# A two-layer graph network: destination order in blocks of 128 nodes, 440 tiles in place of 464, with three bf16 tables for the look-ups and four gather buffers

## The edit

The order by destination gets blocks of 128 nodes (25 of them), so that 440 tiles (55 groups) hold it; `by_src` keeps its 464. A one-hot row now has 128 nodes, so both look-ups by destination take three matmuls of 128 rows per tile, with three bf16 tables, in place of one of 128 and one of 64 rows. Layer 1 gathers into four buffers, and its last chunk has 5 groups. Loops over pairs of groups get an odd group behind them where they need it. The number of windows stays at 78. The diff, cut to its core:

```diff
+def wide_base_vector(nc, dve, E, H, link, T0, blk):
+
+    dve.wait_ge(H.done, 1)
+    link(nc.vector.tensor_copy(H.c[:, 0], H.ps[:, :]))
+    link(nc.vector.tensor_tensor_scan(H.c[:, 1], E.ones[0:B, 0:B], H.c[:, 0], 0.0, ALU.mult, ALU.add))
+    nc.vector.tensor_copy(H.nt[:, 0:1], H.c[:, 1, B - 1:B]).then_inc(H.s_nt, 1)
+    link(nc.vector.tensor_tensor(H.c[:, 2], H.c[:, 1], H.c[:, 0], ALU.subtract))
+    dve.wait_ge(H.s_first, 1)
+    link(nc.vector.tensor_scalar(H.nt[:, 1:2], H.psb[:, 0:1], float(P - 1), None, ALU.add))
+    link(nc.vector.tensor_copy(H.i[:, 0:1], H.nt[:, 1:2]))
+    link(nc.vector.tensor_scalar(H.i[:, 1:2], H.i[:, 0:1], 7, None, ALU.arith_shift_right))
+    nc.vector.tensor_copy(H.nt[:, 2:3], H.i[:, 1:2]).then_inc(H.s_nt, 1)
+    dve.wait_ge(H.s_first, 2)
+    link(nc.vector.tensor_scalar(H.nt[:, 3:4], H.psb[:, 2:3], 0.5, None, ALU.mult))
+    link(nc.vector.tensor_scalar(H.nt[:, 0:1], H.psb[:, 2:3], P / 2, None, ALU.mult))
+    link(nc.vector.tensor_tensor(H.nt[:, 3:4], H.nt[:, 3:4], H.nt[:, 2:3], ALU.add))
+    link(nc.vector.tensor_tensor(H.nt[:, 0:1], H.psb[:, 1:2], H.nt[:, 0:1], ALU.add))
+    nc.vector.tensor_scalar(H.M[:, 0:E.ND], E.iota[0:B, 0:E.ND], H.nt[:, 3:4], None, ALU.is_ge).then_inc(H.s_M, 1)
+    link(nc.vector.tensor_scalar(T0, H.c[:, 2], H.nt[:, 0:1], None, ALU.add))
+    dve.wait_ge(H.s_blk, 1)
+    link(nc.vector.tensor_scalar(blk, H.psb[0:1, 0:E.ND], 0.5, float(E.NB2 - 1), ALU.mult, ALU.min))
+
+
+def wide_base_tensor(nc, pe, E, H):
+    inpair, prev, after = (m[:, :, :].rearrange("p q r -> p (q r)") for m in (E.inpair, E.prev, E.pairafter))
+    pe.wait_ge(H.s_nt, 1)
+    nc.tensor.matmul(H.psb[:, 0:1], inpair, H.nt[:, 0:1], start=True, stop=True)
+    nc.tensor.matmul(H.psb[:, 1:2], prev, H.nt[:, 0:1], start=True, stop=True).then_inc(H.s_first, 1)
+    pe.wait_ge(H.s_nt, 2)
+    nc.tensor.matmul(H.psb[:, 2:3], after, H.nt[:, 2:3], start=True, stop=True).then_inc(H.s_first, 1)
+    pe.wait_ge(H.s_M, 1)
+    nc.tensor.matmul(H.psb[0:1, 0:E.ND], E.ones[0:B, 0:1], H.M[:, 0:E.ND], start=True, stop=True).then_inc(H.s_blk, 1)
+
...
+        self.hT1 = sb("t_hT1", [B, P], F32)
...
+    nc.tensor.matmul(T.ps[:, 0:2 * B], T.hT1[:, :], T.WKV[:, :], start=True, stop=True)
     for j in (0, 1):
-        lhs = T.hT2[:, j].rearrange("p k c -> p (k c)")
-        nc.tensor.matmul(T.ps[:, j, 0:2 * B], lhs, T.WKV[:, :], start=True, stop=True)
-        last = nc.tensor.matmul(T.ps[:, j, 2 * B:], lhs, T.WQ[:, :], start=True, stop=True)
...
 def tables_scalar_second(nc, act, E, T, it):
 
     act.wait_ge(T.s_rest, it + 2)
-    two = bass.ds(it * 2, 2)
-    nc.scalar.activation(T.t2[:, :, :], T.rest[0:B], ACT.Copy).then_inc(T.s_t2, 1)
-    nc.scalar.activation(E.kvA[B:P, two, :], T.rest[B:P, :, 0:2 * B], ACT.Copy)
-    nc.scalar.activation(E.qA[B:P, two, :], T.rest[B:P, :, 2 * B:], ACT.Copy).then_inc(T.s_t2, 1)
+    nc.scalar.activation(E.kv[:, bass.ds(it, 1), 1, :], T.rest[:, None, 0:2 * B], ACT.Copy)
+    nc.scalar.activation(T.t2[:, :], T.rest[0:B, 2 * B:], ACT.Copy).then_inc(T.s_t2, 1)
+    nc.scalar.activation(E.qA[B:P, bass.ds(it * 2, 2), :], query_part(T.rest[B:P]), ACT.Copy).then_inc(T.s_t2, 1)
 
 
...
                 rank_tensor_start(nc, pe, E, R, E.T0S[:, :])
+                def looked_up(it, par, blocks):
+                    def tables():
+                        pe.wait_ge(s_ohDT, nth(it, par, 1))
+                        pe.wait_ge(s_pay, nth(it, par, 1))
+                        for j in range(GS):
+                            for k in range(3):
+                                last = nc.tensor.matmul(psKV[:, j], ohDT[:, par, j], E.kv[:, bass.ds(blocks[j], 1), k, :],
+                                                        start=(j % 4 == 0 and k == 0), stop=(j % 4 == 3 and k == 2))
+                        last.then_inc(s_kv, 1)
+
+                    rank_tensor_group(nc, pe, E, R, it, par, tables)
+
                 with pe.Fori(0, n) as it:
...
-                            for j in range(GS):
-                                nc.tensor.matmul(psKV[:, j], ohDT[:, par, j], E.kvA[:, bass.ds(blocks[par * GS + j], 1), :],
-                                                 start=(j % 4 == 0), stop=False)
-                            for j in range(GS):
-                                last = nc.tensor.matmul(psKV[:, j], ohDT[0:B, par, j],
-                                                        E.kvC[:, bass.ds(blocks[par * GS + j], 1), :], start=False, stop=(j % 4 == 3))
-                            last.then_inc(s_kv, 1)
...
-CHUNKS = (16, 14, 12, 8, 8)
+CHUNKS = (16, 14, 12, 8, 5)
 
 
 def phase_layer1(nc, E, sem):
 
 
-    NT, H, W, V = E.NT, 8, E.RH, B + 1
+    NT, H, W, V = E.ND, 8, E.RH, B + 1
...
-        g = tmp("g", [P, 2, GS, W])
+        GB = 4
+        g = tmp("g", [P, GB, GS, W])
         el = tmp("el", [P, NT, H])
         lg = tmp("lg", [P, NT, H])
...
-        erA = tmp("erA", [P, E.NB, H], BF16)
-        erC = tmp("erC", [B, E.NB, H], BF16)
-        er1 = tmp("er1", [P, E.NB, H])
-        er2 = tmp("er2", [P, E.NB, H], BF16)
+        er = tmp("er", [P, 3, E.NB2, H], BF16)
+        er1 = tmp("er1", [P, E.NB2, H])
...
-        s_line, s_g, s_st = ([sem(f"y_{n}{k}") for k in (0, 1)] for n in ("line", "g", "st"))
+        s_line = [sem(f"y_line{k}") for k in (0, 1)]
+        s_g, s_st = ([sem(f"y_{n}{k}") for k in range(GB)] for n in ("g", "st"))
...
-                    par = i % 2
-                    if i >= 2:
-                        pool.wait_ge(s_el, i - 1)
-                        pool.wait_ge(s_st[par], 16 * (i // 2))
+                    par = i % GB
+                    if i >= GB:
+                        pool.wait_ge(s_el, i - GB + 1)
...
                     for j in range(GS):
-                        nc.tensor.matmul(out[:, j], ohT[:, par, j], erA[:, bass.ds(blocks[j], 1), :], start=(j == 0), stop=False)
-                    for j in range(GS):
-                        last_ = nc.tensor.matmul(out[:, j], ohT[0:B, par, j], erC[:, bass.ds(blocks[j], 1), :], start=False,
-                                                 stop=(j == GS - 1))
+                        for k in range(3):
+                            last_ = nc.tensor.matmul(out[:, j], ohT[:, par, j], er[:, k, bass.ds(blocks[j], 1), :],
+                                                     start=(j == 0 and k == 0), stop=(j == GS - 1 and k == 2))
                     last_.then_inc(s_er, 1)
...
-                    nc.vector.tensor_scalar(ohT[:, par], line[:, par], E.lane[:, 0:1], None, ALU.is_equal).then_inc(s_ohT, 1)
+                    nc.vector.tensor_scalar(ohT[:, par], line[:, par], E.lane128[:, 0:1], None, ALU.is_equal).then_inc(s_ohT, 1)
...
-                link(nc.vector.tensor_copy(erA[:, :, :], ps))
-                link(nc.vector.tensor_tensor(er1[:, :, :], ps, erA[:, :, :], ALU.subtract))
-                link(nc.vector.tensor_copy(er2[:, :, :], er1[:, :, :]))
-                nc.vector.tensor_copy(erA[B:P], er2[B:P])
-                nc.vector.tensor_tensor(erC[:, :, :], er1[0:B], er2[0:B], ALU.subtract).then_inc(s_erA, 1)
+                ps = psX[0][:, 0:E.NB2 * H].rearrange("p (b h) -> p b h", h=H)
+                link(nc.vector.tensor_copy(er[:, 0], ps))
+                link(nc.vector.tensor_tensor(er1[:, :, :], ps, er[:, 0], ALU.subtract))
+                link(nc.vector.tensor_copy(er[:, 1], er1[:, :, :]))
+                nc.vector.tensor_tensor(er[:, 2], er1[:, :, :], er[:, 1], ALU.subtract).then_inc(s_erA, 1)
...
-                base_vector(nc, dve, E, H, link, E.T0D[:, :], E.blkD[:, :])
+                wide_base_vector(nc, dve, E, H, link, E.T0D[:, :], E.blkD[:, :])
...
-    NT, NT0 = E.NT, E.NT0
+    NT, NT0 = E.ND, E.NT0
...
+    E.NB2 = -(-E.NB // 2)
+    E.ND = -(-((E.NT0 * P + E.NB2 * (P - 1)) // P) // GS) * GS
     E.NK = E.NB * (B // BK)
-    E.NW = -(-(E.NT0 + E.NK) // (2 * WIN)) * 2
+    E.NW = -(-(E.NT0 + E.NB2 * (P // BK)) // (2 * WIN)) * 2
     E.NPX = (E.NW + 1) * WIN
-    sdt = nc.dram_tensor("by_dst", (P, E.NT * E.RD), F32, kind="Internal").ap()
+    sdt = nc.dram_tensor("by_dst", (P, E.ND * E.RD), F32, kind="Internal").ap()
...
-            E.kvA = E.U[:, at:at + NB2 * B].bitcast(BF16).rearrange("p (b c) -> p b c", c=2 * B)
-            E.kvC = E.U[0:B, at + NB2 * B:at + 2 * NB2 * B].bitcast(BF16).rearrange("p (b c) -> p b c", c=2 * B)
+            E.kv = E.U[:, at:at + E.NB2 * 3 * B].bitcast(BF16).rearrange("p (b k c) -> p b k c", k=3, c=2 * B)
```

More of the change, by code:

```diff
@@ L100, in masks @@
     E.lane = sb("lane", [P, 1], F32)
+    E.lane128 = sb("lane128", [P, 1], F32)
+    E.shift = sb("shift", [B, P], F32)
+    E.inpair = sb("inpair", [B, B // 2, 2], F32)
+    E.prev = sb("prev", [B, B // 2, 2], F32)
+    E.pairafter = sb("pairafter", [B, B // 2, 2], F32)
     E.iotab = sb("iotab", [P, B], BF16)
@@ L442, in pairs_vector_masks @@
     link(nc.vector.tensor_copy(Q.f[:, 1:3], Q.i[:, 2:4]))
-    link(nc.vector.tensor_scalar(first, first, float(E.NT - 1), None, ALU.min))
```

(87 more changed lines are left out.)

109 lines of the change are left out of this document (67 added, 42 removed).

## The program it belongs to

```python
# layer 0: row, col = src, dst
W_k = ssp(edge_attr @ wk1_w + wk1_b) @ wk2_w + wk2_b
keys_j = W_k[:, None, :] * h_keys[col] @ wkl_w + wkl_b
qk = jnp.sum(h_queries[row] * keys_j, -1) / jnp.sqrt(jnp.float32(DK))
alpha = segment_softmax(qk, row)
W_v = ssp(edge_attr @ wv1_w + wv1_b) @ wv2_w + wv2_b
msg_j = alpha[:, :, None] * (W_v[:, None, :] * h_values[col] @ wvl_w + wvl_b)
aggr = segment_sum(msg_j, row)
# layer 1: 8 heads, batch norm and a 64-1024-64 network behind it
e = jax.nn.leaky_relu(el[src] + er[dst], NEG_SLOPE)
alpha = segment_softmax(e, dst)
rst = segment_sum(alpha[:, :, None] * feat[src], dst)
```

## The kernel as it stood

| what | us |
|---|---|
| time, median of 3 (lowest, highest) | 3256.42 (3252.98, 3258.24) |
| the profiled execution, time and span | 3248.01, 3246.3 |
| first sort, scatters to `by_dst` (416), first and last start | 233.7 to 766.8 |
| second sort, scatters to `by_src` (464), first and last start | 832.1 to 1441.6 |
| layer 0's logits, first load of `by_src` | 1447.1 |
| layer 1, gathers of `table1` (464), first and last start | 2052.5 to 2684.2 |
| layer 1, one-hots for `er` (60 of them), first and last start | 2055.9 to 2239.7 |
| layer 1, first chunk's softmax begins | 2256.3 |
| layer 1, last chunk's softmax begins | 2695.0 |
| last matmul of the window sums | 2853.9 |

### One profiled run, no edit

How to read it: one execution, slowest core, us unless ns; L and a number is a source line. 1 busy time by engine, 2 the same in 40 slices (tenths; PEclk the granted TensorE clock), 3 DMA queues, 4 the chain that set the end, 5 groups by cost and what they waited for, 6 DMA issues and landing times. The chain is left out here.

```text
span 3246.3 us, 48948 instructions
## 1 busy us (share of the span) xinstructions
PE 2138.6 (66%) x13480; PEld 1430.2 (44%) x13481; DVE 1757.5 (54%) x3765; ACT 564.3 (17%) x1223; POOL 1356.8 (42%) x1373
## 2 busy tenths in 40 slices
PE   7757666761777777747746562564736554978996
PEld 3444344441444444426636432453625444864333
DVE  5667666663666656648866536224644665643001
ACT  4513333330211111113300010000000000011221
POOL 2117777773577777750000000577677760000000
PEclk9975555555555555555558755555555555579997
DMA  9951111112333333325507400454323342210000
GB/s 142 279 140 41 38 40 39 40 40 109 108 99 98 97 98 95 97 71 163 165 21 262 132 0 0 110 145 106 102 69 106 91 78 44 66 39 1 0 0 10
DMA packets 146349, 274.12 MB, mean 84 GB/s; under 512 B 51919, under 2 KB 58848, under 8 KB 146172
## 3 DMA queue, kind: packets, MB, share of 16 engines
q1 hardware_dynamic: 84828, 164.84, 17.4%
q0 software_dynamic: 52608, 91.35, 12.5%
q10 hardware_dynamic: 8864, 17.36, 1.4%
HBM read 180.08 MB, written 96.50 MB: 85 GB/s over the span
## 5 line engine op out<-in xcount | busy, mean ns | idle before, releaser
L1519 POOL DMA_INDIRECT y_g<-table,srcI x464 | 459.1, 989 | 391.1 <-POOLq L2576 220.3
L834 POOL DMA_INDIRECT by_src<-payS,RS_row x464 | 461.3, 994 | 213.5 <-issue 142.1
L2511 POOL DMA_INDIRECT by_dst<-payD,RD_row x416 | 402.3, 967 | 191.2 <-issue 129.9
L1618 PE MATMUL y_ps<-rows,y_val 128*128 x1248 | 285.7, 420 | 63.6 <-DVE y_val L1751 57.9
L1618 PEld LDWEIGHTS y_ps<-rows,y_val 128*128 128x128 f32 x1248 | 272.0, 330 | 98.9 <-issue 98.9
L1751 DVE SCALAR_TENSOR_TENSOR y_val<-y_nodes,keyD,y_lg 128x128 f32 x624 | 172.3, 346 | 105.4 <-issue 105.4
L1951 PE MATMUL d_ps<-d_hn,d_w1T 128*128 128x448 f32 x448 | 183.6, 556 | 17.8 <-ACT d_hn L1996 17.8
L1282 POOL MEMSET n_sel<- 68x64 f32 x1 | 0.1, 148 | 389.1 <-POOLq L1136 389.1
L192 PE MATMUL RS_psP<-RS_ohlo,RS_ohhi 128*128 128x512 f16 x472 | 123.0, 441 | 43.0 <-DVE RS_ohlo L179 43.0
L775 PE MATMUL psKV<-scratch,ohDT 128*128 x464 | 71.7, 286 | 106.7 <-DVE payS L816 106.7
L2041 DVE TENSOR_SCALAR acc<-d_psY,d_c 64x448 f32 x7 | 4.7, 676 | 239.7 <-PE d_psY L1899 239.7
(11 more groups left out here) (547 smaller groups left out, 4590.7 us busy)
## 6 DMA issues: line engine op xcount, KB each, us to landing
by_src<-unset POOLq DMA_DIRECT2D x8, 3770.0 KB
l_rows<-by_src SPq DMA_DIRECT2D x58, 520.0 KB, 3.3
a_rows<-by_src SPq DMA_DIRECT2D x58, 520.0 KB, 4.5
rows<-by_dst_h SPq DMA_DIRECT2D x78, 292.0 KB
by_dst_h<-y_g ACTq DMA_DIRECT2D x58, 292.0 KB, 2.9
RS_line<-line_src SPq DMA_DIRECT2D x60, 256.0 KB, 3.3
lineD<-line_dst SPq DMA_DIRECT2D x60, 256.0 KB, 3.4
y_line<-line_dst SPq DMA_DIRECT2D x60, 256.0 KB, 3.3
```

Of the source, the lines that this page charges most:

```text
L834: nc.gpsimd.indirect_dma_start(out=E.ss_rows, out_offset=bass.IndirectOffsetOnAxis(ap=R.row[:, par, j:j + 1], axis=0), in_=pay[:, par, j, ...
L1519: nc.gpsimd.indirect_dma_start(out=g[:, par, j, :], out_offset=None, in_=E.table1, in_offset=bass.IndirectOffsetOnAxis(ap=E.srcI[:, i * GS ...
L1618: nc.tensor.matmul(psA[u][:, bass.ds(at[WIN + j], 1), 0:V], val[:, u, j], rows[:, u, bass.ds(at[j], 1), 0:V], start=False, stop=False)
L2511: nc.gpsimd.indirect_dma_start(out=E.sd_rows, out_offset=bass.IndirectOffsetOnAxis(ap=R.row[:, par, j:j + 1], axis=0), in_=pay[:, par, j, ...
```

## Forecast, written ahead of the run

The order by destination feeds the second sort and layer 1, and in neither is its length alone the bound. From 3256 us, -22 us for the sort and -14 us for layer 1 gave 3220 us, range 3192 to 3252 us.

## On the chip

Change in run time: -0.62%.

The changed kernel takes 3232.8 us (median of 4; 3231.14 to 3235.96) against 3256.73 us in the same runs: a ratio of 0.9938, 95% interval 0.9926 to 0.995, so 16 to 24 us less. The profiled executions took 3248.01 us before and 3231.14 us after (spans 3246.3 and 3229.2).

The account below looks back on a forecast made before the run.

Parts of the forecast that it names:

- -22 us for this sort: Second sort: 55 groups at 10.7 us make 588 us in place of 610, not the 31 us three groups are worth.
- -14 us for layer 1: Layer 1: sum of +50 for er's look-up, -47 and -14 for waits, -3 for the smaller last chunk.
- the choice of 10.7 us: Second sort: time per group, taken from 10.5 to 10.8 us for the loop through VectorE and TensorE.
- forecast +50 us: Layer 1's er look-up: eight more matmuls lengthen each group to 4.25 us; 234 us in place of 184.
- forecast -64 us: Layer 1 after the first chunk starts: -47 us y_el waits, -14 us exponential waits, -3 us smaller last chunk.
- The gathers ... end near 2640: Layer 1: gathers, three groups fewer and with more buffers, end near 2640 in place of 2684.
- the 46.6 us of waits that were to vanish: Layer 1: VectorE's 46.6 us of waiting for y_el goes away as the gathers end earlier.
- 14 us less were forecast: Layer 1: some 14 us of the 17.4 us of waits for ScalarE's exponential go away.
- The forecast's way to a slower kernel: Layer 1: gather waits stay, er's 50 us meet only 3 us against them, 3281 us; slower by over 0.2%: 0.11.

## Review

### Why the prediction was right in its direction and total, and wrong in two terms

The forecast was 3220 us (3192 to 3252); 3232.8 us was measured, against 3256.7 us before. The gain came from the second sort. Of the forecast's two terms, -22 us for this sort and -14 us for layer 1, the first was too small a gain by 6 us, and the second came out with the wrong sign, at +6 us. The two errors have opposite signs and cancel in part; that is luck, and the total owes it some of its nearness.

**The main cause.** The second sort scatters its rows with GpSimd, which took 10.4 to 10.5 us per group of eight on the mean in all eight kernels measured, and it has 55 groups in place of 58. First to last scatter fell from 609.5 to 574.9 us. With the order by destination put back to 464 tiles alone it took 609.8 us again, at a granted clock of 0.71, and the kernel 3300 us.

**The sort, forecast -22 us, measured -28 us.** The forecast let eight more matmuls lengthen the loop of VectorE and TensorE from 9.4 to between 10.5 and 10.8 us and took 10.7. The matmuls cost 1.1 us as forecast (3.31 us against 2.22), and the loop came out level with GpSimd, as forecast: its steps were 10.4 to 10.5 us in the first 15 groups, where it set the pace, and 10.3 us on the mean behind them, where GpSimd did. With the third matmul left out, the scatters took 576.9 us against 574.9. The step that failed is the choice of 10.7 us; the lower end of the forecast's own interval, 9.4 + 1.1 = 10.5 us, would have given 578 us, 3 us from what was measured.

The higher clock has a small part in it. TensorE was granted 0.69 of full speed on average there, 0.50 before. In the first 15 groups the 16 matmuls between the look-up and VectorE's next step (RS_psL) took 1.01 us a group, nearly as before (1.04 us), though the clock averaged 0.74 from 840 to 980 us; from group 16 on they took 0.65 to 0.89 us in most groups, at an average of 0.67 from 980 to 1370 us. With the third matmul of the look-up left out RS_psL took 1.01 us in every group, at an average of 0.64. So what counts is on which matmuls the upper level, 2.4 GHz, falls. In the changed kernel it fell on RS_psL hardly before GpSimd led, and there it shortened the loop by up to 0.4 us a group.

The scatters alone gave 34.6 us; 7.1 us of it went where no term of the forecast looked, between the last scatter and the next stage (5.5 to 12.7 us). It is the DRAIN with which GpSimd closes the stage: 8.56 us in the five kernels with 55 groups, 1.37 us in the three with 58. The former have an odd group of straight code behind GpSimd's loop; why its DRAIN takes longer then isn't shown.

**The look-up of er, forecast +50 us, measured +50 us.** Its one-hots span 234.1 us in place of 183.8, and chunk 0 starts 49 us later from the first gather. The way of reasoning held: a group waits for the copy of the one before it, so TensorE's eight matmuls add their full 1.0 us (3.13 us for 24, 2.11 us for 16). With the eight left out, and er so less precise, the kernel took 3190.5 us. The forecast gave the third matmul of 128 rows the price of those before, though one of those had 64 rows. The Trainium skill, "TensorE: Matmul & The Clock Gate", section "LDWEIGHTS (loading the stationary operand)", says that a weight load's time goes by its columns and not by its rows. The trace agrees: 105 ns for 128x128 and 102 ns for 64x128 before.

**What layer 1 gives back, forecast -64 us, measured -43 us.** This is the step that failed, "The gathers ... end near 2640", from which the waits for y_el (ScalarE's copies of el out of the gathered rows) were to vanish. From chunk 0's start to the last add it took 598 us before and 555 us after. From the first gather's start to the last one's it took 617.5 us, where the forecast's 2640 us means 587.5 and the kernel before had 631.7. The forecast counted GpSimd's groups and buffers, but not that the copies that free the buffers stand behind ScalarE's exponential of chunk 0, and that this moves with the very 50 us added before chunk 0. GpSimd's longest wait grew from 15.5 to 48.5 us in spite of two more buffers; of the 46.6 us of waits that were to vanish 17.3 us stayed, ahead of chunk 2, and the waits for exponentials fell only from 17.4 to 12.5 us, where 14 us less were forecast. With this exponential placed six groups later and nothing else changed, the kernel took 3206.5 us, the gathers took 577.4 us, and both waits were gone but for 3.5 us. So layer 1 ended at +6 us in place of the -14 forecast.

**The four buffers.** Forecast only as a part of the gathers' earlier end, they are worth 23 us: with two the kernel took 3255.9 us, level with the kernel before. The change without them would have been no gain. Each lets GpSimd gather one more group while ScalarE stands in the exponential: its longest wait was 65.8 us with two and 48.5 us with four.

**Missed altogether: empty tiles.** In the kernel before 439 of 464 tiles held edges, in the changed one 428 of 440, and an empty tile's gather reads one row 128 times. In the 464-tile version of the changed kernel, pointing the padding at 128 different rows took 25 us off (3300 to 3275 us). That leaves 42 us for the tiles as such, close to the 45 expected; it would be more if the spreading helps the changed kernel too, as the changed kernel's own 12 empty tiles still read row 0 (its last two groups took 13.5 and 14.1 us), and the changed kernel with its padding spread wasn't tried. In the kernel before the effect was smaller than in that version: its last four groups took 12 to 17 us each, and TensorE waited 4.8 us for rows.

**The slower side.** The forecast's way to a slower kernel was that the waits don't close, because the gathers aren't the release that matters, with 3281 us. Its premise held in part: what held back the buffers was ScalarE's place in line. But 43 of the forecast 64 us came back all the same.

**Open.** Layer 0 and the node stage, whose 464 tiles didn't change and whose code got one memset more, took 6.0 us more (605.4 to 611.4 us), most of it in the logits (first to last load 183.4 to 187.6 us). The experiments show 187.5 us or more as well, with 58 groups too. VectorE's waits for these loads, but for the longest, add up to 20.1 us before and 24.9 us after, and the loads took 3.3 and 3.5 us from issue to landing (medians). Why they are slower isn't known.

### What to carry to other kernels

An engine that works in order carries every queue that hangs on it: before counting what fewer transfers or more buffers bring, look for an instruction on the freeing engine that waits for the compute stage, and ask how it moves when that stage moves. Here a single exponential placed six groups later was worth 26 us, as much as the whole change.

When a matrix product is made one term longer, price it in the loop it stands in: in the sort's loop, which had as much time to spare beside GpSimd, it cost nothing that could be measured, in the loop of er, where every group waited for the last, 42 us.

Padding rows of a gather should not all point at one row, and tiles that hold only padding should be few.

The seam between two stages belongs into the sum as well: here one closing instruction of GpSimd took back 7 of 35 us.

### What the runs showed of the hardware

An indirect gather in which all 128 rows read the same row of device memory is slow: about 14 us a group of eight tiles in place of 10, and the software queue took 80% of the 16 engines' time for 723 packets over 40 us (0.71 us each), where ordinary tiles took 16.9% for 976 packets in 40 us (0.11 us each). This is the queue's row in that version's DMA view from 2690 to 2730 us, and behind it from 2600 to 2640 us:

```profile
q0 software_dynamic: 723, 0.86, 80.0%
```

```profile
q0 software_dynamic: 976, 1.15, 16.9%
```

TensorE's clock rose without more matmuls. In the second sort of the kernel before (840 to 1380 us) it was 0.50 of full speed, 1.2 GHz, throughout; in the six runs that have the changed kernel's three 128-row matmuls per tile there it was 0.67 to 0.71 on average, a mixture of that level and 2.4 GHz. With one of the three left out it was 0.64, though TensorE then issued 2544 matmuls in 520 us against 2545 before the change and was busy for 343.93 us against 389.00. What TensorE did differently was to run the second matmul of a tile on 128 rows in place of 64, right behind the first. The cause wasn't isolated.

A DRAIN of GpSimd at the end of a stage with indirect scatters took 1.37 us where its last group stood inside the hardware loop (three kernels) and 8.56 us where one more group stood behind the loop (five kernels). The cause is open.
